# Two graph layers with float32 split in two: value and score product issued as one 512-column product per weight load

## What was changed

The value product and the score product of a batch have the same stationary operand, the two parts of the transposed x1. The change keeps the value weights beside the three slots of gT in one SBUF tensor, and a matmul now takes both as its moving operand, by a strided slice of 2 times 256 columns, into one PSUM bank that holds both results. 12 matmuls of 512 columns stand where 24 of 256 stood. The value product so moves from b1 to b2. The order of the steps of TensorE, ScalarE and VectorE is changed around it, the output product waits for the lo part of v after its first two matmuls and not before them, and the first and last steps are written anew; the last batch keeps two separate products.

```diff
-        wvT_h, wvT_l = sb("wvT_h", [P, C, D], F32R), sb("wvT_l", [P, C, D], F32R)
+        vg_h, vg_l = sb("vg_h", [P, C, 1 + RING, D], F32R), sb("vg_l", [P, C, 1 + RING, D], F32R)
+        wvT_h, wvT_l = vg_h[:, :, 0], vg_l[:, :, 0]
...
-        gT_h, gT_l = ring("gT_h", [P, C, N], F32R), ring("gT_l", [P, C, N], F32R)
+        gT_h, gT_l = [vg_h[:, :, 1 + i] for i in range(RING)], [vg_l[:, :, 1 + i] for i in range(RING)]
...
-        ps_v, ps_rel, ps_ssq, ps_o = bank("ps_v"), bank("ps_rel"), bank("ps_ssq"), bank("ps_o")
+        ps_ssq, ps_o = bank("ps_ssq"), bank("ps_o")
+        ps_vr = ctx.enter_context(nc.psum_tensor("ps_vr", [P, T, 2, 256], F32))
+        ps_v, ps_rel = ps_vr[:, :, 0], ps_vr[:, :, 1]
...
-            def v_product(b):
+            def vr_product(b):
 
                 if b.first:
                     pe.wait_ge(wvT_l_ready, 1)
                 if b.bank_reused:
                     pe.wait_ge(v_l_ready, b.b)
-                product(ps_v, x1T_h[b.slot], x1T_l[b.slot], wvT_h, wvT_l).then_inc(v_done, 1)
-
-            def rel_product(b):
-
-                if b.bank_reused:
-                    pe.wait_ge(s_ready, b.b)
                 pe.wait_ge(gT_h_ready, b.b + 1)
-                product(ps_rel, x1T_h[b.slot], x1T_l[b.slot], gT_h[b.slot], gT_l[b.slot],
-                        await_mov_lo=lambda: pe.wait_ge(gT_l_ready, b.b + 1)).then_inc(rel_done, 1)
+                both = slice(0, b.slot + 2, b.slot + 1)
+                for j in range(2):
+                    cut = slice(j * P, (j + 1) * P)
+                    for c in range(2):
+                        nc.tensor.matmul(ps_vr[:, j], x1T_h[b.slot][:, c, cut], vg_h[:, c, both], start=(c == 0), stop=False)
+                    for c in range(2):
+                        nc.tensor.matmul(ps_vr[:, j], x1T_l[b.slot][:, c, cut], vg_h[:, c, both], start=False, stop=False)
+                    if j == 0:
+                        pe.wait_ge(gT_l_ready, b.b + 1)
+                    for c in range(2):
+                        last = nc.tensor.matmul(ps_vr[:, j], x1T_h[b.slot][:, c, cut], vg_l[:, c, both], start=False, stop=(c == 1))
+                last.then_inc(vr_done, 1)
+
+            def last_rel_product(b):
+
+                pe.wait_ge(yT_l_ready, B)
+                pe.wait_ge(gT_h_ready, B)
+                product(ps_y, x1T_h[b.slot], x1T_l[b.slot], gT_h[b.slot], gT_l[b.slot],
+                        await_mov_lo=lambda: pe.wait_ge(gT_l_ready, B)).then_inc(last_rel_done, 1)
+
+            def last_v_product(b):
+
+                pe.wait_ge(v_l_ready, b.b)
+                product(ps_v, x1T_h[b.slot], x1T_l[b.slot], wvT_h, wvT_l).then_inc(last_v_done, 1)
...
-                pe.wait_ge(v_l_ready, b.b + 1)
                 pe.wait_ge(s_h_ready, b.b + 1)
+                pe.wait_ge(v_h_ready, b.b + 1)
                 product(o_bank(b), s_h[b.slot], s_l[b.slot], v_h[b.slot], v_l[b.slot],
+                        await_mov_lo=lambda: pe.wait_ge(v_l_ready, b.b + 1),
                         await_stat_lo=lambda: await_s_lo(b)).then_inc(o_done, 1)
 
-            def o_product_halves(b, between):
-
-                operands = (ps_o, s_h[b.slot], s_l[b.slot], v_h[b.slot], v_l[b.slot])
-                pe.wait_ge(r2_halves, 2 * b.b)
-                pe.wait_ge(v_l_ready, b.b + 1)
-                pe.wait_ge(s_h_ready, b.b + 1)
-                product_half(0, *operands, await_stat_lo=lambda: await_s_lo(b))
-                between()
-                product_half(1, *operands).then_inc(o_done, 1)
-
             def step(b0, b1, b2, b3):
 
                 y_product(b0)
-                sum_squares(b3)
+                if b3:
+                    sum_squares(b3)
+                vr_product(b2)
                 x1_transpose(b1)
-                rel_product(b2)
                 h_product(b0)
                 g_product(b1)
-                v_product(b1)
                 o_product(b2)
...
-            for i in range(LOOP_END, B - 1):
+            for i in range(LOOP_END, B):
                 step(*(batch(i - lag) for lag in range(4)))
-            y_product(batch(B - 1))
-            sum_squares(batch(B - 4))
-            x1_transpose(batch(B - 2))
-            rel_product(batch(B - 3))
-            h_product(batch(B - 1))
-            g_product(batch(B - 2))
-            v_product(batch(B - 2))
-
-            def while_layernorm_and_split_run():
-                rel_product(batch(B - 2))
-                sum_squares(batch(B - 3))
-                x1_transpose(batch(B - 1))
-            o_product_halves(batch(B - 3), while_layernorm_and_split_run)
+            sum_squares(batch(B - 3))
+            vr_product(batch(B - 2))
+            x1_transpose(batch(B - 1))
             g_product(batch(B - 1))
-            v_product(batch(B - 1))
-            rel_product(batch(B - 1))
             o_product(batch(B - 2))
+            last_rel_product(batch(B - 1))
+            last_v_product(batch(B - 1))
             sum_squares(batch(B - 2))
             o_product(batch(B - 1))
...
-                act.wait_ge(v_done, b.b + 1)
+                if b.last:
+                    act.wait_ge(last_v_done, 1)
+                else:
+                    act.wait_ge(s_ready, b.b + 1)
...
                 y_hi(b0)
-                x1T_hi(b1)
-                row_norm(b3)
+                if b3:
+                    row_norm(b3)
                 if b4:
                     std_2(b4)
                 if b_next:
                     x_hi(b_next)
+                x1T_hi(b1)
                 s_hi(b2)
+                v_hi(b2)
                 square(b2)
-                g_hi(b1)
                 fold_hi(b2)
                 std_1(b0)
-                v_hi(b1)
+                g_hi(b1)
                 layernorm_1(b0)
...
-                pick_sums(b3)
+                if b3:
+                    pick_sums(b3)
                 if b4:
                     variance_2(b4)
                 y_lo(b0)
+                if b3:
+                    invert_norm(b3)
+                    residual_2(b3)
+                weigh(b2)
+                if b4:
+                    scale_2(b4)
                 x1T_lo(b1)
-                invert_norm(b3)
-                weigh(b2)
-                residual_2(b3)
+                residual_1(b0)
                 v_lo(b2)
-                residual_1(b0)
                 statistics_1(b0)
                 dve.wait_ge(st1_halves, 2 * b0.b + 2)
                 if b4:
-                    scale_2(b4)
+                    shift_2(b4)
                 variance_1(b0)
                 g_lo(b1)
-                if b4:
-                    shift_2(b4)
                 scale_and_shift_1(b0)
```

More of the change, by code:

```diff
@@ L141, in gnn_two_layers @@
         a_done, a_h_ready, a_l_ready = sem("a_done"), sem("a_h_ready"), sem("a_l_ready")
-        wvT_done, wvT_h_ready, wvT_l_ready = sem("wvT_done"), sem("wvT_h_ready"), sem("wvT_l_ready")
+        wvT_h_ready, wvT_l_ready = sem("wvT_h_ready"), sem("wvT_l_ready")
         y_done, h_done, x1T_done, g_done = sem("y_done"), sem("h_done"), sem("x1T_done"), sem("g_done")
-        v_done, rel_done, sum_done, o_done = sem("v_done"), sem("rel_done"), sem("sum_done"), sem("o_done")
+        wv_turned = sem("wv_turned")
+        vr_done, sum_done, o_done = sem("vr_done"), sem("sum_done"), sem("o_done")
+        last_rel_done, last_v_done = sem("last_rel_done"), sem("last_v_done")
         x_h_ready, x_l_ready = sem("x_h_ready"), sem("x_l_ready")
@@ L356, in _ @@
             pe.wait_ge(wv_loaded, 16)
-            transposed(ps_v, wv_in).then_inc(wvT_done, 1)
+            transposed(ps_v, wv_in).then_inc(wv_turned, 1)
             h_product(batch(0))
@@ L366, in _ @@
             g_product(batch(0))
-            v_product(batch(0))
+            h_product(batch(2))
             x1_transpose(batch(1))
-            rel_product(batch(0))
-            h_product(batch(2))
+            vr_product(batch(0))
             g_product(batch(1))
-            v_product(batch(1))
+            y_product(batch(3))
             o_product(batch(0))
-            for i in range(3, LOOP_FIRST):
+            vr_product(batch(1))
+            sum_squares(batch(0))
+            x1_transpose(batch(2))
+            h_product(batch(3))
+            g_product(batch(2))
+            o_product(batch(1))
+            for i in range(4, LOOP_FIRST):
                 step(*(batch(i - lag) for lag in range(4)))
@@ L435, in x1T_hi @@
                 if b.slot_reused:
-                    act.wait_ge(rel_done, b.b - RING + 1)
+                    act.wait_ge(vr_done, b.b - RING + 1)
                 nc.scalar.copy(x1T_h[b.slot][:], ps_x1T[:]).then_inc(x1T_h_ready, 1)
@@ L509, in _ @@
             nc.scalar.copy(wk_h[:], wk_in[:]).then_inc(wqk_h_ready, 1)
-            act.wait_ge(wvT_done, 1)
-            nc.scalar.copy(wvT_h[:], ps_v[:]).then_inc(wvT_h_ready, 1)
+            act.wait_ge(wv_turned, 1)
+            nc.scalar.copy(wvT_h, ps_v).then_inc(wvT_h_ready, 1)
             x_hi(batch(2))
```

(112 more changed lines are left out.)

6 lines of the change are left out of this document (3 added, 3 removed).

## The computation

```python
# x: (32, 256, 256) float32, adj: (256, 256); weight, Wq, Wk, Wv: (256, 256); bias: (256,)
def layer_0(x, adj, weight, bias):
    y = einsum('nm,bmd->bnd', adj, x)
    return einsum('bnd,do->bno', y, weight) + bias
def layer_1(x, adj, Wq, Wk, Wv):
    q = einsum('bnd,ed->bne', x, Wq)
    k = einsum('bnd,ed->bne', x, Wk)
    v = einsum('bnd,ed->bne', x, Wv)
    rel = adj.T[None] * einsum('bnd,bmd->bnm', q, k)
    rel = rel / norm(rel, axis=2, keepdims=True)
    return einsum('bnm,bmd->bnd', rel, v)
x = layernorm(x + layer_0(x, adj, weight, bias))
x = layernorm(x + layer_1(x, adj, Wq, Wk, Wv))
```

## Baseline

| what | value |
|---|---|
| median of 3 runs | 327.55 us (327.49 to 327.66) |
| span of the profiled execution | 322.7 us |
| PE (matmuls) busy | 306.8 us, 95% |
| PEld (weight loads) busy | 302.3 us, 94% |
| DVE busy | 259.8 us, 81% |
| ACT busy | 198.4 us, 61% |
| POOL busy | 204.4 us, 63% |
| share of DVE idle, 100 to 200 us | 16.28 of 100 us |

### Its profile

One profiled execution on the slowest core, in us unless ns is written; L12 is line 12 of the kernel. 1 busy time (PEld: TensorE's weight loads), 2 busy tenths in 40 slices (PEclk: granted clock), 3 DMA queues, 4 the chain that ended last, 5 costly groups with the idle time before them and its releaser, 6 DMA issues. The chain is left out here.

```text
span 322.7 us, 7973 instructions
## 1 busy us (share of the span) xinstructions
PE 306.8 (95%) x2516; PEld 302.3 (94%) x2516; DVE 259.8 (81%) x813; ACT 198.4 (61%) x425; POOL 204.4 (63%) x226
## 2 busy tenths in 40 slices
PE   2899999999999999999999999999999999999990
PEld 2799999999999999999999999999999999999980
DVE  1575878888997787799778779987877998788794
ACT  3465655766666666666666666766667666665641
POOL 3716646667756766775676677667666766665542
PEclk9999999999999999999999999999999999999996
DMA  7510102120122211011111101211110112100002
GB/s 182 168 42 0 36 1 67 67 64 17 53 67 66 68 65 40 31 59 65 65 65 65 53 29 48 65 65 65 65 56 37 37 65 65 65 33 35 33 27 106
DMA packets 10432, 18.56 MB, mean 58 GB/s; under 512 B 1136, under 2 KB 1904, under 8 KB 10416
## 3 DMA queue, kind: packets, MB, share of 16 engines
q1 hardware_dynamic: 10048, 17.70, 16.7%
q0 software_dynamic: 80, 0.26, 0.7%
q10 hardware_dynamic: 288, 0.39, 0.4%
HBM read 9.96 MB, written 8.39 MB: 57 GB/s over the span
## 5 line engine op out<-in xcount | busy, mean ns | idle before, releaser
L804 POOL TENSOR_TENSOR x_l<-x_in,x_h 128x512 fp32r<-128x512 f32 x32 | 42.0, 1314 | 75.2 <-ACT x_h L408 75.0
L632 DVE CUSTOM_DVE_ANT_0 ssq_diag<-ps_ssq,ident 128x128 f32<-128x128 f32 x64 | 16.0, 288 | 39.5 <-PE ps_ssq L307 39.5
L428 ACT ACTIVATE x<-r,shift,rstd 128x256 f32<-128x256 f32 x64 | 35.0, 595 | 18.7 <-DVE shift L599 17.9
L810 POOL TENSOR_TENSOR xb<-x_in,bias_in 128x512 f32<-128x512 f32 x32 | 41.8, 1305 | 7.4 <-DVE shift L669 3.4
L827 POOL TENSOR_TENSOR s_l<-s,s_h 128x512 fp32r<-128x512 f32 x31 | 40.3, 1300 | 9.1 <-ACT s_h L455 6.9
L820 POOL TENSOR_SCALAR x<-r,rstd,shift 128x256 f32<-128x256 f32 x62 | 34.8, 571 | 6.2 <-DVE shift L669 6.1
L443 ACT CAST gT_h<-ps_g 128x512 fp32r<-128x512 f32 x32 | 18.8, 586 | 30.2 <-PE ps_g L228 30.2
L455 ACT CAST s_h<-s 128x512 fp32r<-128x512 f32 x32 | 19.9, 622 | 25.9 <-DVE s L626 25.9
L841 POOL TENSOR_TENSOR fold_l<-fold,fold_h 128x256 fp32r<-128x256 f32 x31 | 22.9, 739 | 16.0 <-ACT fold_h L468 16.0
L414 ACT CAST yT_h<-ps_y 128x512 fp32r<-128x512 f32 x32 | 18.7, 586 | 20.2 <-PE ps_y L228 20.1
L220 PE MATMUL ps_rel<-gT_h,x1T_h 128*128 128x256 f32 x128 | 28.1, 301 | 0.0
(11 more groups left out here) (102 smaller groups left out, 1011.7 us busy)
## 6 DMA issues: line engine op xcount, KB each, us to landing
x_in<-in_x_dram SPq DMA_DIRECT2D x31, 256.0 KB, 2.6
out_dram<-x SPq DMA_DIRECT2D x31, 256.0 KB, 2.0
x_in<-in_x_dram ACTq DMA_DIRECT2D x1, 256.0 KB, 4.3
adj_in<-in_adj_dram SPq DMA_DIRECT2D x1, 256.0 KB, 4.1
w_in<-in_L_gnn_weight_dram SPq DMA_DIRECT2D x1, 256.0 KB, 4.5
bias_in<-in_L_gnn_bias_dram POOLq DMA_DIRECT2D x1, 256.0 KB, 8.0
wv_in<-in_L_gnn_Wv_dram SPq DMA_DIRECT2D x1, 256.0 KB, 8.2
wq_in<-in_L_gnn_Wq_dram SPq DMA_DIRECT2D x1, 256.0 KB, 7.7
```

The lines of the kernel that those rows point to most:

```text
L428: last = nc.scalar.activation(x1[b.slot][:, t], r[b.slot][:, t], ACT.Identity, bias=shift1[b.slot][:, t:t + 1], scale=rstd1[b.slot][:, t:t ...
L804: nc.gpsimd.tensor_tensor(x_l[b.slot][:], x_in[b.slot][:], x_h[b.slot][:].bitcast(F32), ALU.subtract).then_inc(x_l_ready, 1)
L810: nc.gpsimd.tensor_tensor(xb[b.slot][:], x_in[b.slot][:], bias_in[:], ALU.add).then_inc(xb_ready, 1)
```

## Measured

New time over old: 1.0026, so close to no change.

The changed kernel takes 328.46 us against 327.56 us, both medians of 10 runs: 1.0026 times the time of the kernel before, 95% interval 1.0014 to 1.0037. It is slower by a quarter of a per cent, where 325.0 us was forecast. The measured time lies inside the stated range of 320.5 to 330.0 us, but on the other side of the time before.

A forecast was written before the change was run, and what follows sets the result against it. The prediction took TensorE to bound the steady state, busy 99.97 of 100 us. It summed 327.55 us, less 5.5 us for the merge, plus 3 us of waits, to 325.0 us, range 320.5 to 330.0.

The forecast's parts named there:

- the first and last steps: First and last steps of the kernel: taken as even, so nothing was put down for them.
- -5.5 us for the merge: Merged matmuls on TensorE: 0.16 to 0.32 us saved a step, 5 to 10 us over some 30 steps, lower end likelier.
- +3 us for new waits: TensorE stalls at g and the output product: 0.05 to 0.15 us a step, 1.5 to 4.5 us given back.
- the 9.31 us that the prediction took for every step: Steady state before the change: one step read as 159.44 - 150.13 = 9.31 us, with TensorE as the bound.
- The cause named: VectorE's own loop, near 9 us with waits for std and g's hi part, delays lo parts: 0.05 to 0.15 us a step.
- The strongest way to the other side: VectorE's loop, in series with x1T and v, stalls TensorE 0.3 us a step: 9 us against 6, 330.5 us; slower given 0.28.

## Afterwards

### Why the prediction was wrong: the first and last steps were not even

**What decided the outcome.** The prediction summed -5.5 us for the merge and +3 us for new waits, and took the first and last steps as even. That last step failed. From the first transpose of x1 to the y product of batch 4, TensorE had 1.70 us less to do and took only 0.28 us less, so 1.42 us went into waits. From the last y product to the last matmul it took 24.02 us against 20.52 us; 1.18 us of that are a value product that is now made one step later, and 2.32 us are waits. From the last matmul to the end it was 8.96 us against 8.55 us. That makes 4.15 us lost at the two ends, where nothing was put down. With the ending of before put back alone, the stretch behind the last y product and the tail were 2.25 us shorter together and the kernel took 0.9965 of the time before (0.9941 to 0.9989), where the change as made took 1.0026 (1.0014 to 1.0037). A second pair of runs shows the same. With a hold on VectorE removed from both kernels (below), the loop of the new order was 2.69 us shorter, the stretch behind the last y product was 3.45 us longer, and from the first transpose to the last matmul they were even, 293.48 and 293.45 us.

**The steady part came out near by luck.** From the y product of batch 4 to that of batch 31 the traces give -1.96 us. Against the whole sum the merge was worth 31 x 0.13 = 4.1 us and not 5.5, and the waits between these two products grew by some 1.6 us (27 x 0.13 less 1.96) and not by 3: about -2.5 us together, as forecast, because two misses cancel. With the 4.15 us of the ends that gives the +1.67 us that the traces show behind the first transpose. The waits grew by so little because the old order had 2.2 us of waits of its own there (9.50 and 9.45 us steps beside the 9.31 us that the prediction took for every step), and the new order had 3.9 us.

**What the ending lost.** In the steady state other batches' products stand between a result and the product that needs its copy and split. In the last steps there are few. In the new ending the value and score products of batch 30 are one and wait for g to be copied and split, and nothing stands between the last transpose and g of the last batch. The squares of batch 29, g of batch 31 and the last output product each waited, 0.54, 0.77 and 0.53 us before their first matmul. Of the 3.91 us from the last y product to the end the old ending returned 2.25. Of the other 1.66 us, 1.31 us are the displaced value product of batch 29, which the start no longer has. The run with the old ending changed the orders of three engines and took the two products of batch 30 apart together, so which of these returned how much is not shown. The waits of the first steps, of which 0.36 us was for g before a merged product and 0.57 us for the lo part of v before an output product, were not tried.

**The merge itself.** Predicted was 0.16 to 0.32 us a step, 5 to 10 us in all, with 0.227 us for a 512-column matmul. Measured was 0.229 us, against twice 0.120, so 0.13 us a step and some 4 us in all where TensorE is the bound. The mechanism held and the duration was off by 0.002 us; but the gain is the small difference of 0.240 and 0.229 us, 0.011 us where 0.013 us was the least expected, so one per cent on the long matmul took a sixth of it.

**What was given back in the loop.** Predicted were stalls of 0.05 to 0.15 us a step at g and at the output product, from VectorE's loop. They came in the loop at g, for the lo part of the transposed x1: loop steps took 9.337 us against 9.17 us without waits. The cause named was only half of it. A ring of hand-overs ran from the weighing of the scores through GpSimd's two subtractions and a sum, its bias add, the shift of the first layernorm on VectorE, ScalarE's layernorm and back, 9.44 us in the step shown. One link in it was a hold: the shift, 0.16 us of work, was kept until GpSimd's bias add was over. With the shift reading one tensor from SBUF per instruction and nothing else changed, a loop step took 9.179 us and the kernel 0.9939 of the time before (0.9914 to 0.9963). With the loop written out and the hold left in, steps took 9.222 us, so some 0.12 us of the excess went with the loop; why a loop adds it is not shown.

**What the change is really worth.** The same edit of the shift in the kernel before also made it faster, to 0.9948 (0.9923 to 0.9974), with steps of 9.307 us in place of 9.369 us. Without the hold, the loop's 21 steps take 195.44 us in the old order and 192.75 us in the new, the 0.13 us a step of the merge in full. With it they took 196.75 and 196.08 us. The ring thus swallowed three quarters of the merge's gain in the loop, and with the two products apart in the new order (24 matmuls of 256 columns) the loop was no longer than with the merge, 9.324 us a step. With hold and ending both mended, the changed order ran in 321.43 us, 0.9867 of the time before. A part of that belongs to the shift and not to the change: the kernel before with the same shift took 324.91 us in the same sitting, so the change with the old ending was worth 3.5 us by the medians (four runs on its side), of which the two traces show 1.56 us behind the first transpose.

**The strongest way to the other side**, as the prediction put it, was that VectorE's loop stalls TensorE by 0.3 us a step, for 330.5 us. The stall in the loop was 0.17 us, and the sign turned for the other reason, the two ends.

**What stays open.** Over the first 20 us the profiled executions differ by up to 2.8 us, in when the first weights arrive and in two of them in the granted clock (0.59 from 12.2 to 16.4 us in the profile of the changed kernel), for the same program up to there. The measured 0.9 us is less than the 1.67 us of the traces behind that point; no run here tells whether the new order's start is on average shorter.

### What to carry to other kernels

A change that shortens the steady step of a pipeline has to be priced at both ends as well: read what fills each gap in the first and last steps before, and what of it the change removes. Where a product moves to another step, compare the ends by their waits and not by their lengths, since work has moved as well. Before counting a gain on the engine that is busy all the time, follow the closed ring of the other engines for one step and add up its links; if it is as long as the bound, the gain stops there (here 9.44 us stood beside 9.17 us of work). In that ring look for short operations that last too long and end when an operation of another engine ends.

### What the runs showed of the hardware

A VectorE scalar_tensor_tensor with two tensors in SBUF, 128x2 elements, took 0.16 us with GpSimd idle, and up to 1.27 us beside a GpSimd add of 1.29 us. In the kernel after it lasted 0.34 to 0.60 us in 27 steps and ended with that add each time, within 0.05 us. The same operation of the second layernorm took 0.39 to 0.49 us in 28 steps of the kernel before and ended with GpSimd's subtraction fold_l (0.74 us); with those holds left in, steps were 9.31 us, without a wait on TensorE. Made of tensor_scalar instructions with one tensor and a per-partition scalar, two of them took 0.34 us beside the same add. Operations of VectorE that read PSUM and one SBUF tensor ran beside GpSimd at their usual length (v_l 0.68 us beside s_l; r from ps_o, two in 0.88 us beside x_l). The Trainium skill, "SBUF — State Buffer", section "Who interferes with whom", says that a VectorE instruction with two SBUF inputs contends with a GpSimd instruction that reads SBUF, and that the port pair they share is an exclusive lock, where the order of issue decides who is held. The traces agree, by the 1.27 us and the 0.34 us above.

A matmul of 512 columns with its weight load took 0.229 us at the granted clock of 1.00, one of 256 columns 0.120 us, so halving the number of weight loads for the same columns saved 4.5% of that product.

The same steps took 9.337 us inside a hardware loop with the semaphore values in registers, and 9.222 us written out, as long as the ring of hand-overs between engines set the step. Where TensorE set it, with the hold removed, the loop's steps took 9.179 us and the written-out ones ahead of it 9.16 to 9.18 us.
